# The routed expert tail of a graph and mixture kernel: when the second bank's weights are loaded, and how far ahead each row gather is issued

### What is the reference?

```python
def _bank_residual(x2, Wr, br, W1, b1, W2, b2):
    probs = jax.nn.softmax(x2 @ Wr + br, axis=-1)
    expert = jnp.argmax(probs, axis=-1)
    gate = jnp.take_along_axis(probs, expert[:, None], axis=-1)[:, 0]
    ...
    h = jax.nn.gelu(jnp.einsum('ecd,edf->ecf', buf, W1) + b1[:, None, :], approximate=False)
    out = jnp.einsum('ecf,efd->ecd', h, W2) + b2[:, None, :]
    y = out.reshape(e * CAP, d)[slot]
    return y * (gate * keep.astype(x2.dtype))[:, None]
...
y = shared
y = y + _bank_residual(x2, Wr_sp, br_sp, W1_sp, b1_sp, W2_sp, b2_sp)
y = y + _bank_residual(x2, Wr_fq, br_fq, W1_fq, b1_fq, W2_fq, b2_fq)
```

### What was edited?

The four loads of the second bank are no longer issued together behind the base stores. All wait until the units of the earlier stages are used, and then one goes out when TensorE has transposed 3 tiles, the next at 6, 9 and 12. GpSimd issues six gathers instead of four before its loop, and then one gather, of tile q+6, right behind the addition of tile q; before, the gathers of tiles 4 to 6 stood in front of the first addition, and from q = 3 on the gather of tile q+4 stood in front of the addition of tile q. As a side of this, the gathers of tiles 17 to 22 are no longer issued behind the wait for all of the first bank's additions, except those that come after it in the queue.

```diff
             sp.wait_ge(mx_full, MJ[("su", 5)] + 1)
-            for e in (0, 2):
-                load_bank(1, e)
             sp.wait_ge(w_used, len(UNITS))
-            for e in (4, 6):
+            for e in range(0, E, 2):
+                sp.wait_ge(xt_full, 3 + 3 * (e // 2))
                 load_bank(1, e)
...
             pool.wait_ge(rows_stored, 96)
-            for q in range(4):
+            for q in range(6):
                 fetch_rows(q)
             for q in range(2 * NS):
                 if q == NS:
                     for i in range(3):
                         pool.wait_ge(y_added[i], 16 * len(range(i, NS, 3)))
-                for f in range(4, 7) if q == 0 else range(q + 4, min(q + 5, 2 * NS)) if q >= 3 else ():
-                    fetch_rows(f)
                 if q == 0:
                     pool.wait_ge(out_stored, 32 * NT)
                 pool.wait_ge(y_ready, q + 1)
@@
                     .then_inc(y_added[q % 3], 16)
+                if q + 6 < 2 * NS:
+                    fetch_rows(q + 6)
```

### What did one profiled run look like?

The page is one execution under the profiler, slowest core; times in us unless marked ns, Lnnn a source line. Parts: engine busy times, 40 slices in busy tenths (PEclk is TensorE's granted clock), DMA queues, the critical chain, the costliest instruction groups (busy, mean ns, idle before and its releaser), DMA issues.

```text
span 1620.9 us, 23883 instructions
## 1 busy us (share of the span) xinstructions
PE 1471.6 (91%) x9035; PEld 1194.2 (74%) x9035; DVE 979.8 (60%) x1759; ACT 439.0 (27%) x843; POOL 308.0 (19%) x196
## 2 busy tenths in 40 slices
PE   4798988888999999999999899998999999598998
PEld 3677777776777877877787787886877779386765
DVE  7778677879974493258436667677424454562333
ACT  4423111131241130122013343334422511432322
POOL 1000001134303004002201121312112110013655
PEclk9899998999999999999999999999999999799999
DMA  5112323342222001002101010100010394528342
GB/s 159 48 62 94 100 86 132 135 147 91 86 109 73 1 12 61 26 2 95 53 1 52 2 53 26 53 26 27 26 53 27 85 216 130 182 62 298 53 76 41
DMA packets 52281, 123.92 MB, mean 76 GB/s; under 512 B 8561, under 2 KB 28936, under 8 KB 45038
## 3 DMA queue, kind: packets, MB, share of 16 engines
q1 hardware_dynamic: 17863, 71.59, 13.4%
q10 hardware_dynamic: 24454, 40.56, 7.7%
q0 software_dynamic: 9856, 10.28, 3.5%
HBM read 92.87 MB, written 40.22 MB: 82 GB/s over the span
## 4 chain that ended last, share of the span: by engine, by line
PE 75%; DVE 13%; issue 4%; DMA 3%; ACT 3%; POOL 1%; PEld 0%; DVEq 0%; ACTq 0%; PEldq 0%; POOLq 0%
PE ps L634 9%; PE ps L636 9%; PE ps L635 9%; PE ps L2278 6%; PE ps L694 4%; PE ps L692 4%; PE ps L645 4%; PE ps L646 4%; PE ps L647 4%; PE ps L3049 3%; PE ps L3071 3%; PE ps L974 2%; DMA d_w<-arena 2%; PE ps L842 2%; DVE XL L1465 1%
## 5 line engine op out<-in xcount | busy, mean ns | idle before, releaser
L634 PE MATMUL ps<-wslot,XH 128*125 128x512 f32 (+1 forms) x520 | 202.2, 389 | 7.7 <-DVE XL L1465 6.1
L636 PE MATMUL ps<-wslot,XL 128*125 128x512 f32 (+1 forms) x520 | 200.6, 386 | 0.0
L635 PE MATMUL ps<-wslot,XH 128*125 128x512 f32 (+1 forms) x520 | 200.5, 386 | 0.0
L2935 POOL CAST wslot<-arena 128x2048 fp32r<-128x2048 f32 x25 | 47.6, 1905 | 721.0 <-PEq L3017 366.1
L645 PE MATMUL ps<-XH,wslot 128*128 128x500 f32 (+1 forms) x336 | 123.3, 367 | 15.9 <-DVE XL L1465 9.0
L1470 DVE TENSOR_TENSOR arena<-ps,arena 125x512 f32<-125x512 f32 x150 | 98.1, 683 | 55.1 <-PE ps L636 44.1
L692 PE MATMUL ps<-CTr,Hhi 125*128 125x500 f32 (+1 forms) x360 | 121.8, 352 | 0.0
L646 PE MATMUL ps<-XH,wslot 128*128 128x500 f32 (+1 forms) x336 | 121.7, 362 | 0.0
L634 PEld LDWEIGHTS ps<-wslot,XH 128*125 128x125 f32 x520 | 96.4, 185 | 33.2 <-DVE XL L1465 7.5
L647 PE MATMUL ps<-XL,wslot 128*128 128x500 f32 (+1 forms) x336 | 120.9, 360 | 0.0
L2278 PE MATMUL ps<-arena 125*128 x1330 | 96.3, 228 | 26.2 <-DVE arena L2552 22.3
(11 more groups left out here) (457 smaller groups left out, 3020.0 us busy)
## 6 DMA issues: line engine op xcount, KB each, us to landing
arena<-in_units SPq DMA_DIRECT2D x29, 1024.0 KB, 4.8
arena<-in_units SPq DMA_DIRECT2D x8, 2048.0 KB, 10.5
d_w<-arena ACTq DMA_DIRECT2D x10, 625.0 KB
d_wt<-arena ACTq DMA_DIRECT2D x10, 625.0 KB, 4.3
rows<-in_rows ACTq DMA_DIRECT2D x22, 256.0 KB, 4.0
d_kv<-V SPq DMA_DIRECT2D x20, 250.0 KB
arena<-d_kv SPq DMA_DIRECT2D x20, 250.0 KB
arena<-d_wt ACTq DMA_DIRECT2D x2, 2187.5 KB
```

The source lines that it names most:

```text
L634: pe.matmul(o, lhsT=xh[:, k, s], rhs=H4[:, k, 0:nw], start=k == 0, stop=False, skip_group_check=True)
L635: pe.matmul(o, lhsT=xh[:, k, s], rhs=L4[:, k, 0:nw], start=False, stop=False, skip_group_check=True)
L636: last = pe.matmul(o, lhsT=xl[:, k, s], rhs=H4[:, k, 0:nw], start=False, stop=k == K - 1, skip_group_check=True)
```

### How fast was the old version?

| | |
|---|---|
| time, median of 3 runs | 1622.51 us (1621.39 to 1624.24) |
| the profiled execution's own time | 1623.2 us |
| its span, from the first to the last instruction | 1620.9 us |
| mean granted TensorE clock | 0.971 of full speed |
| busy: TensorE, VectorE, ScalarE, GpSimd | 91%, 60%, 27%, 19% of the span |
| chain that ended last, by engine | PE 75%, DVE 13%, issue 4%, DMA 3%, ACT 3%, POOL 1% |

### What was expected?

TensorE was taken to pace the tail at 3.94 us a tile, with about 12 us lost to late rows; 12 less 3 us of remaining stalls saves 9 us, giving 1613.5 us, range 1609.5 to 1620.5.

### What happened to the run time?

New time over old: 0.9921, so faster.

The kernel takes 1610.55 us after the change (median of 6 runs, 1606.91 to 1614.25) against 1623.44 us before it (6 runs, 1621.39 to 1626.14). The ratio is 0.9921, with a 95% interval of 0.9902 to 0.9940: about 13 us, 0.8%, faster; small, but clear of the noise. The profiled execution took 1612.3 us, its span is 1610.3 us.

A forecast was written before the change was run, and what follows sets the result against it.

The forecast's parts named there:

- TensorE paces the tail at 3.94 us a tile: Tail: undisturbed, each tile's output product starts 3.94 us behind the last one's; thirty-three steps would be 130.0 us.
- About 12 us are lost: Tail: 141.9 us pass on the chain against 130.0 us of undisturbed steps; late rows and slower restarts take the difference.
- The largest loss, 8 us: Gather issued at 1482.78, landing 10.60 us later: some 6 us lost waiting, about 2 us more in slow matmuls behind it.
- the smaller ones: Tail: smaller late arrivals of gathers, about 4 us, which should vanish; one is the gather held between the banks.
- One tile more of lead for each gather: Tail: each gather gets 3.94 us more lead, about 8 us in place of 4.
- 3 us of stalls: Tail after the change: allowance for stalls left while loads share the queues over tiles 3 to 15.
- the sum: Tail: 12 us lost less 3 us of stalls left, so 9 us saved.
- a dozen tiles could lose 0.8 us each: Tiles under the spaced loads: gathers still take 10.6 us against about 8 of lead, losing near 0.8 us a tile.
- the way to the other side: Tail: spaced loads and buffer waits lose 10 to 14 us where 8 were; time 1620 to 1625 us; no separate chance.
- 12.4 us a load: Second bank's loads, one at a time: about 12.4 us each, released every 11.8 us, so the queues stay shared.
- The waits for free result buffers: Tail under the spaced loads: these waits would grow too, within the case ending at 1620 to 1625 us; no separate size.
- A gather held behind the wait between the banks: Tail, between the banks: one of the smaller late arrivals, about 4 us together, that should vanish.

### Why was the prediction right?

The prediction was 1613.5 us, between 1609.5 and 1620.5, and faster; 1610.55 us was measured, 0.9921 of the time before (0.9902 to 0.9940), near the lower end of that range. **The main cause is the earlier issue of the row gathers.** Done alone, it took the kernel from 1622.53 to 1613.10 us, to 0.9937 of its time (0.9914 to 0.9959), and cut from 16.2 us to 5.1 us what TensorE loses in the tail, the 34 tiles of the two expert banks at the end of the program (the loss is TensorE's time there beyond its undisturbed pace). Moving the weight loads alone made the kernel slower, 1.0034 (1.0017 to 1.0050).

1. *TensorE paces the tail at 3.94 us a tile, and what is lost are waits for late rows.* Right. The step is the same after the change. With the earlier gathers and only 2 of the 8 MB loaded, the tail ran at that pace from the first tile to the last, with 0.0 us lost.

2. *About 12 us are lost.* Mis-sized: 16.2 us were lost in the trace before. The prediction counted 33 full steps between the first and the last product on the chain. But the last product that the chain shows is that of tile 32, the last but one, and the step to it has no transposes: 31 steps of 3.94 us and one of 3.50 us, 125.7 us and not 130.0. The chain skips what the end doesn't hang on, so steps are to be counted in the engine's own timeline.

3. *The largest loss, 8 us, is one gather (that of tile 7) that lands under the second bank's loads.* Right in size, 8.05 us, and in cause: with 2 of the 8 MB loaded and the old gathers, this gather landed in 4.0 us in place of 10.60, and its step lost 1.10 us. What the prediction called the smaller ones, 4 us, are the other 8.2 us. They had nothing to do with the loads for the most part: 6.6 us were still lost behind that step with a quarter of the loads. The gathers were issued little more than 4 us before their use (that of tile 7 at 1482.78 us, with TensorE ready for its rows at 1487.2) and landed in 3.9 us at the median, so one that was a little slower was late.

4. *One tile more of lead for each gather removes the small ones and shrinks the large one; 3 us of stalls stay.* Right in the main: 3.4 us stayed, at tiles 5, 6 and 11 under the loads, and behind them TensorE is busy without a gap. The saving was 12.8 us where the sum said 9, by the mis-sized loss of point 2. The 3 us were set and not worked out, so that they came so near is in part luck. And not each gather got more lead: that of tile 6 now stands behind the first addition and goes out some 6.5 us later than before. With the loads left together this cost 3.38 of the 5.1 us; in the full change it cost nothing.

5. *The loads, one at a time, keep the queues shared over more tiles, and a dozen tiles could lose 0.8 us each.* This was the way to the other side, and it is what the moved loads do without the lead: the tail then lost 17.0 us, in several stalls of 2 us and one of 6. The prediction's 12.4 us a load was a median that mixed lone loads with the burst; spaced, the four took 8.3 to 12.5 us. The queues were shared as it said: the DMA engines were busy 0.92, 0.93 and 0.84 of the three windows of 12 us from 1482 us on. The waits for free result buffers that it feared are not in the list of VectorE's waits in the tail, neither before nor after the change nor with either half of it alone. With the lead the spaced loads do no harm that was seen: 3.4 us lost against 5.1 us with the loads together. That difference is one of two single traces; the intervals of the timed ratios, 0.9921 and 0.9937, overlap, so a gain by the spacing isn't shown.

6. *A gather held behind the wait between the banks is among the small losses.* Seen in the trace, where the step of 3.54 us too much at tile 19 went when only that hold was lifted; in time, 0.9994 (0.9983 to 1.0006), it didn't show.

That the loads reach the gathers, though the two are issued by different engines, fits the share of the DMA engines: 1.05 with 338 GB/s in 1482 to 1494 us of the kernel before, the gather of tile 7 landing after 10.60 us. With a quarter of the loads and the old gathers the share in that window was 0.63 with 109 GB/s, and this gather landed in 4.0 us. The Trainium skill, "DMA: Bandwidth & Descriptors", section "Issuing engines are not separate DMA queues", says that DMAs of the scalar, sync and gpsimd engines run on the same 16 DMA engines and interleave; the trace agrees. Its section "Queues, rings and completion order" adds that each DMA engine turns between its queues packet by packet; no run here shows the packets' order.

### What carries over to other kernels?

Compare the lead of a prefetch, from issue to use in the consumer's timeline, with its landing times under the traffic that runs at the same time, not with the median: a lead of 4 us against a median of 3.9 us lost time all along the tail, and 8 us held even where a gather took 8 to 12 us, but for 3 to 5 us in all. Take the lead for each tile by itself, since a new order can shorten one while it lengthens the rest. In this kernel it paid to lengthen the lead, and not to move the traffic that collides with it: spreading the loads with the short lead only spread the stalls. And where one wait is long, count the losses of all steps one by one; here the one long wait was half of it.

### What did the runs show of the hardware that was not expected?

- A wait costs more than itself where the clock falls behind it. Behind the wait of 6.19 us in the kernel before, the four transposes took 1.11 us (0.60 in other tiles) and the granted clock was 0.84 and 0.88 of full speed in the two windows of 12 us from 1482 us on, which mixes its two levels, 1.2 and 2.4 GHz; the step lost 8.05 us. It need not be so long a wait: at tile 19 TensorE waited 1.07 us for rows and 0.72 us for ScalarE, the granted clock was 0.61 from 1556 to 1559 us, the next sixteen matmuls took 3.36 us (1.95 in other tiles), and the step lost 3.54 us. Behind the two waits of 0.89 and 0.54 us in the kernel after, the clock stayed at 1.00.
- The longest landing of a gather of 256 KB, in one trace each: with all four loads of 2 MB issued together 10.6 us (kernel before) and 12.7 us (gathers six ahead); with the loads one at a time 7.8 us (old gathers) and 9.5 us (kernel after); with one load of the four 7.8 us (old gathers) and 5.9 us (gathers six ahead). The smallest time was 2.1 or 2.2 us in all of them.
- The code ahead of the tail does the same work in all these kernels, yet tile 0's product started between 1466.0 and 1473.9 us in the profiled executions, which were not all on one chip. That is more than half of the whole gain, so single executions are to be compared by the steps inside the tail and not by their ends.
